# Order of the expert tiles in a fused two-layer kernel: the first token blocks are finished beside each layer's last tiles

### Which function is being tuned?

```python
    # x: 8 x 256 tokens, width 256
    x = _layernorm(x + _L0_attn_ref(x, ...))     # gated convolution mixer and MLP
    x = _layernorm(x + _L0_ffn_ref(x, ...))      # MoE: 32 experts (96 wide) with 16 small ones (128 wide), top 4
    x = _layernorm(x + _L1_attn_ref(x, ...))     # attention, 16 heads of 128, groups of 256 tokens
    x = _layernorm(x + _L1_ffn_ref(x, ...))      # MoE: 16 experts (176 wide), top 4, and a shared expert
    return x
...
        y = jnp.zeros_like(x)
        for e in range(N_EXPERTS):
            w_e = jnp.sum(jnp.where(topk_idx == e, topk_weight, 0.0), axis=-1)
            y = y + w_e[:, None] * _glu_ffn(x, gate_up_weights[e], down_weights[e])
        y = y + _glu_ffn(x, shared_gate_up, shared_down)
```

### What does the change do?

The tile tables are built in another order. The blocks in front (the first 1 in layer 0, the first 2 in layer 1) are "clear": every layer's last 9 (layer 0) or 16 (layer 1) tiles are full ones cut from the ends of the experts' lists, behind all rows of the clear blocks. The number of tiles stays. While these tiles run, SyncE loads the results of the clear blocks into buffers of their own, VectorE adds them (`sum_soon`, no TensorE), and GpSimd and ScalarE norm them. In layer 0 the transposes of block 0 for attention are issued in the loop's iteration of the last tile, and the loads of the other blocks follow `stores_done`. In layer 1 blocks 0 and 1 are also stored to the output in the loop; the part behind the loop is left with blocks 2 and 3. `tables_count` and `tables_tile` get more small VectorE operations, and a new `tables_use` with one more matmul and a wait for it stands between them.

```diff
-TAIL = tuple(range(2, N_BLK)) + (0, 1)
+CLEAR = (1, 2)
+N_END = (9, 16)
+for clear_, end_, e_ in zip(CLEAR, N_END, N_EXP):
+    assert end_ * P <= (N_BLK - clear_) * BLK * TOP_K - e_ * (P - 1)
+SOON = tuple(range(CLEAR[1]))
+TAIL = tuple(range(CLEAR[1], N_BLK))
...
+            yres = [sb(f"yres{i}", [P, TOP_K, D]) for i in range(4)]
...
+            def beside_0(j):
...
+                if j == TILES[0] - N_END[0] + 1:
+                    stores_done(sp, 0, TILES[0] - N_END[0])
+                    for t in range(TT):
+                        result_load(0, t)
+
+            def beside_1(j):
+                p = j - (TILES[1] - N_END[1]) - 2
+                if p == 0:
+                    stores_done(sp, 1, TILES[1] - N_END[1])
+                for t in {0: (0, 1), 1: (2, 3), 4: (4,), 5: (5,), 6: (6,), 7: (7,)}.get(p, ()):
+                    if t >= TT:
+                        sp.wait_ge(c_pair, t + 1)
+                    result_load(1, t)
...
+            def sum_soon(layer, t):
+                y, at, count = result(layer, t)
+                k = TT * layer + t + 1
+                dve.wait_ge(pl_in[at], 16 * count)
+                link(nc.vector.tensor_tensor(y[:, 0:2], y[:, 0:2], y[:, 2:4], ALU.add))
+                linked()
+                link(nc.vector.tensor_tensor(y[:, 0], y[:, 0], y[:, 1], ALU.add))
+                linked()
+                nc.vector.tensor_tensor(xt[:, t, 0:D], xt[:, t, 0:D], y[:, 0], ALU.add).then_inc(c_pair, 1)
+                dve.wait_ge(c_pair, k)
+                nc.vector.bn_stats(bst[:, t % TT], xt[:, t, 0:D]).then_inc(ln_st, 1)
+
+            def beside_0(j):
+                att_low(j)
+                for t in {5: (0,), 4: (1, 2), 3: (3,)}.get(TILES[0] - j, ()):
+                    sum_soon(0, t)
+                if j == TILES[0] - 3:
+                    ln_moments(("e", 0))
+
+            def beside_1(j):
+                t = j - (TILES[1] - N_END[1]) - 5
+                if 0 <= t < TT * len(SOON):
+                    sum_soon(1, t)
+                    if t % TT == TT - 1:
+                        ln_moments(("f", t // TT))
...
-            for t in range(TT):
-                first_sum(t)
-            for c in range(DC):
-                t_att(0, c, c)
+            def beside_0(j):
+                if j == TILES[0] - 1:
+                    for c in range(DC):
+                        t_att(0, c, c)
+
+            expert_pe(0, beside_0)
+            pe.wait_ge(y_ev, TILES[0])
...
+            def tables_use(layer):
+                n = N_END[layer]
+                first = float(TILES[layer] - n)
+                dve.wait_ge(pf_mm, 2 * layer + 1)
+                link(nc.vector.tensor_scalar(cut_e[:, 0:1], ps[0:NE, 7, 2:3], float(n), None, ALU.min))
...
+            def full_tiles(layer):
+                pe.wait_ge(cn_nt, 2 * layer + 1)
+                nc.tensor.matmul(ps[0:NE, 7, 2:3], incl, full_b[:], start=True, stop=True, skip_group_check=True).then_inc(pf_mm, 1)
...
-    for p in range(1, NT):
+    for p in range(1, TT * len(TAIL)):
         do(sums, p)
```

More of the change, by code:

```diff
@@ L140, in build_program @@
         slots = sb("slots", [P, NT, TOP_K], U32)
-        cnt_e = sb("cnt_e", [NE, 1])
+        clear_sum = sb("clear_sum", [P, NE], BF16)
+        cnt_e = sb("cnt_e", [NE, 2])
         gt_e = sb("gt_e", [NE, 16])
         nt_e = sb("nt_e", [NE, 1])
-        nt_b = sb("nt_b", [NE, P], BF16)
+        full_e = sb("full_e", [NE, 1])
+        full_b = sb("full_b", [NE, 1], BF16)
+        cut_e = sb("cut_e", [NE, 2])
+        use_e = sb("use_e", [NE, 2])
+        use_b = sb("use_b", [NE, 2, P], BF16)
         cnt = sb("cnt", [P, NE])
[L146 to L149, removed]
+        sel = sb("sel", [P, 4])
         ij = sb("ij", [P, 1])
-        oneh = sb("oneh", [P, NE])
-        cntj = sb("cntj", [P, 1])
         colj = sb("colj", [P, 3])
+        equal = eqk[:].rearrange("p t k e -> p (t k e)")
+        tab_v = equal[:, 0:4 * (NV + 1)].rearrange("p (r v) -> p r v", r=4)
+        base_v, rows_v, exp_v, end_v = [tab_v[:, i] for i in range(4)]
+        ind = equal[:, 4 * (NV + 1):5 * (NV + 1)]
+        oneh = equal[:, 5 * (NV + 1):5 * (NV + 1) + NV]
+        used_v = equal[:, 6 * (NV + 1):6 * (NV + 1) + NE + 1]
+        pick = wide[:, 0:4 * NV].rearrange("p (r v) -> p r v", r=4)
         xix = sb("xix", [P, P], U32)
@@ L182, in build_program @@
         shl = sb("shl", [P, N_SH, 3 * D], F32R)
+        with ExitStack() as phase:
+            stack.append(phase)
+            yres = [sb(f"yres{i}", [P, TOP_K, D]) for i in range(4)]
+            stack.pop()
         xh = [sb(f"xh{i}", [P, DC, BLK], F32R) for i in range(2)]
@@ L383, in build_program @@
             norms += [("a", b - 1)] * (b > 0) + [("e", b + 1)] * (b < LAST)
-        norms += [("a", LAST)] + [("f", b) for b in TAIL]
+        norms += [("a", LAST)] + [("f", b) for b in SOON + TAIL]
         n_rank = {n: i for i, n in enumerate(norms)}
@@ L390, in mix_split_done, with stores_done, early @@
                 eng.wait_ge(mix_lo_g, n - MIX_V)
-        def stores_done(eng, layer):
-            g1 = TILES[0] + (TILES[1] if layer else 0)
+        def stores_done(eng, layer, n=None):
+            g1 = (TILES[0] if layer else 0) + (TILES[layer] if n is None else n)
             for i in range(NY):
                 eng.wait_ge(y_st[i], 16 * len(range(i, g1, NY)))
-        def result(layer, t):
[L399 to L406, removed]
+        idle = [v[:] for v in yres]
+        soon = [dict(zip((2, 3, 4, 5), idle)), {0: pl[0][:], 2: idle[0], 3: xte[:].rearrange("p a (k d) -> p (a k) d", k=2), 4: idle[2]}]
+        def early(layer, t):
+            return tuple(soon[layer])[t % TT]
+        loads = [(0, t, early(0, t)) for t in range(TT * CLEAR[0])]
+        loads += [(0, t, t % 2) for t in range(TT * CLEAR[0], NT)]
+        loads += [(1, t, early(1, t)) for t in range(TT * CLEAR[1])]
+        loads += [(1, t, t % TT + TT * (t // TT % 2)) for t in range(TT * CLEAR[1], NT)]
+        def result(layer, t):
+            at = [(a, b) for a, b, _ in loads].index((layer, t))
+            i = loads[at][2]
+            buffer = soon[layer][i] if t < TT * CLEAR[layer] else res[i]
+            return buffer, i, sum(k == i for _, _, k in loads[:at + 1])
         def combined(eng, b):
@@ L526, in expert_tiles, with result_load @@
                         chunk(j)
-            def att_load(j):
+            def result_load(layer, t):
+                buffer, i, _ = result(layer, t)
+                sp.dma_start(buffer.bitcast(U32), y_of[:, t]).then_inc(pl_in[i], 16)
+            def beside_0(j):
                 if j % ATT_EVERY == 0 and j // ATT_EVERY < N_RAW_C:
@@ L533, in att_load, with results @@
                     sp.dma_start(raw, w_att[:, c * RAWW:(c + 1) * RAWW]).then_inc(raw_in, 16)
-            expert_tiles(0, att_load)
-            def results(layer, b):
+                if j == TILES[0] - N_END[0] + 1:
[10 more added lines that the diff above has]
+                    result_load(1, t)
+            expert_tiles(0, beside_0)
+            def results(b):
                 for t in range(b * TT, (b + 1) * TT):
[L538 to L541, removed]
+                    if t >= TT + 2:
                         sp.wait_ge(cb_dn[t % 2], (t - TT) // 2)
-                    if layer == 1 and TAIL.index(b) * TT + t % TT >= N_RES:
-                        sp.wait_ge(f_mm, TT + TAIL.index(b) * TT + t % TT - N_RES + 1)
-                    sp.dma_start(res[i].bitcast(U32), y_of[:, t]).then_inc(pl_in[i], 16)
+                    result_load(0, t)
             def share_load(i):
@@ L551, in _ @@
             stores_done(sp, 0)
-            results(0, 0)
-            results(0, 1)
-            results(0, 2)
+            results(1)
+            results(2)
             share_load(0)
-            results(0, 3)
+            results(3)
             share_load(1)
@@ L559, in _ @@
             sp.wait_ge(o_lo, N_BLK * HEADS)
-            expert_tiles(1)
+            expert_tiles(1, beside_1)
             stores_done(sp, 1)
+            sp.wait_ge(c_pair, TT * (1 + len(SOON)))
             for b in TAIL:
-                results(1, b)
+                for t in range(b * TT, (b + 1) * TT):
+                    result_load(1, t)
             sp.wait_ge(store, 16 * N_BLK)
@@ L606, in scatter, with expert_rows @@
                                                 xt[:, i].bitcast(U32), None).then_inc(scat[b], 16)
-            def expert_rows(layer):
+            def expert_rows(layer, beside):
                 g0 = TILES[0] if layer else 0
@@ L635, in expert_rows @@
                         gather(j + AHEAD)
+                    beside(j)
                     y_rows(j)
             def combine(t):
-                at, loads = result(0, t)
-                i, y, n = t % 2, res[at], (t - TT) // 2 * 2
-                pool.wait_ge(pl_in[at], 16 * loads)
+                y, at, count = result(0, t)
+                i, n = t % 2, (t - TT) // 2 * 2
```

(140 more changed lines are left out.)

52 lines of the change are left out of this document (20 added, 32 removed).

### What did one profiled run look like?

How to read it: one execution, slowest core, us unless ns; L and a number is a source line. 1 busy time by engine, 2 the same in 40 slices (tenths; PEclk the granted TensorE clock), 3 DMA queues, 4 the chain that set the end, 5 groups by cost and what they waited for, 6 DMA issues and landing times.

```text
span 1480.4 us, 23078 instructions
## 1 busy us (share of the span) xinstructions
PE 1291.0 (87%) x7316; PEld 1035.0 (70%) x7316; DVE 875.4 (59%) x2521; ACT 663.6 (45%) x1673; POOL 607.9 (41%) x596
## 2 busy tenths in 40 slices
PE   4798867189999999599999999989996789999995
PEld 3687766146555565499989899988996666666674
DVE  4556654335544544278778888888785444444443
ACT  5535522034433343256656666655664223333332
POOL 0421634756666675300021203412314327776743
PEclk9899988589999999799999999999998899999998
DMA  4100101569999897400010100100101149999966
GB/s 126 47 1 1 50 21 61 204 239 354 357 344 359 316 351 267 149 1 1 1 29 3 39 1 29 63 9 23 38 12 48 53 143 323 327 331 323 330 224 211
DMA packets 75239, 215.10 MB, mean 145 GB/s; under 512 B 13936, under 2 KB 35056, under 8 KB 75120
## 3 DMA queue, kind: packets, MB, share of 16 engines
q1 hardware_dynamic: 50160, 147.25, 27.8%
q0 software_dynamic: 22848, 64.28, 13.0%
q10 hardware_dynamic: 2112, 2.10, 0.4%
HBM read 170.97 MB, written 42.60 MB: 144 GB/s over the span
## 4 chain that ended last, share of the span: by engine, by line
PE 50%; POOL 14%; issue 13%; DVE 11%; DMA 6%; ACT 5%; POOLq 0%; SPq 0%; ACTq 0%; DVEq 0%
PE ps L468 27%; PE ps L1560 9%; PE ps L1583 5%; DMA xg<-xs,xix 4%; POOL xs L605 4%; POOL ys L623 4%; POOL xg L617 4%; PE ps L1646 3%; PE ps L1549 2%; PE ps L1572 1%; ACT pr L875 1%; DVE cacc L1011 1%; DVE smx L1298 1%; DVE bst L1041 1%; POOL yl L594 1%
## 5 line engine op out<-in xcount | busy, mean ns | idle before, releaser
L1560 PE MATMUL ps<-wg,xts 128*128 128x448 f32 (+1 forms) x696 | 297.0, 509 | 0.3 <-issue 0.3
L617 POOL DMA_INDIRECT xg<-xs,xix x174 | 167.4, 962 | 67.4 <-issue 53.3
L1583 PE MATMUL ps<-wg,ats 112*128 112x256 f32 (+1 forms) x696 | 191.0, 397 | 2.0 <-DVE ats L1238 1.0
L1583 PEld LDWEIGHTS ps<-wg,ats 112*128 112x128 f32 (+1 forms) x696 | 118.6, 190 | 97.2 <-DVE ats L1238 87.6
L575 POOL TENSOR_TENSOR rstd<-vin,half_c 128x4 f32<-128x4 f32 x16 | 16.4, 1022 | 379.7 <-DVE neg L1053 379.7
L605 POOL DMA_INDIRECT xs<-xt,slots x128 | 130.1, 1016 | 99.7 <-DVE slots L1137 62.6
L1238 DVE COPY ats<-ps 112x256 f32<-112x256 f32 (+1 forms) x174 | 73.5, 422 | 142.9 <-PE ps L1572 142.9
L623 POOL DMA_INDIRECT ys<-pl,yix x116 | 117.7, 1015 | 78.2 <-ACT pl L836 38.1
L821 ACT ACTIVATE sg<-ps 128x224 f32<-128x224 f32 (+1 forms) x174 | 59.0, 339 | 184.4 <-PE ps L1560 184.4
L875 ACT ACTIVATE pr<-ps,smx 128x256 f32<-128x256 f32 x256 | 117.4, 477 | 3.1 <-DVE smx L1300 3.0
L1560 PEld LDWEIGHTS ps<-wg,xts 128*128 128x128 f32 x696 | 106.4, 193 | 1.6 <-issue 1.3
(11 more groups left out here) (258 smaller groups left out, 3614.4 us busy)
## 6 DMA issues: line engine op xcount, KB each, us to landing
wg<-in_moe SPq DMA_DIRECT2D x95, 704.0 KB, 6.2
wg<-in_moe SPq DMA_DIRECT2D x79, 608.0 KB, 5.6
pl<-ys SPq DMA_DIRECT2D x18, 512.0 KB, 3.8
wg<-ys SPq DMA_DIRECT2D x14, 512.0 KB, 6.3
pl<-in_w_att SPq DMA_DIRECT2D x10, 512.0 KB, 7.7
mraw<-in_w_mix SPq DMA_DIRECT2D x7, 512.0 KB, 4.4
xg<-xs,xix POOLq DMA_INDIRECT x174, 5.2
xt<-in_x SPq DMA_DIRECT2D x4, 512.0 KB, 5.9
```

The lines of the kernel that those rows point to most:

```text
L617: pool.indirect_dma_start(xg[g % NX][:].bitcast(U32), None, xs, bass.IndirectOffsetOnAxis(ap=xix[:, j:j + 1], axis=0)).then_inc(xg_in[g % ...
L1560: mm = nc.tensor.matmul(ps[:, 2 + g % 2, 0:n], xts[g % 2][:, c], wg[g % NW][:, c * n:(c + 1) * n], start=c == 0, stop=c == DC - 1, skip_gr ...
L1583: mm = nc.tensor.matmul(ps[:, 6 + g % 2, 0:D], ats[g % 2][0:n, k], wg[g % NW][0:n, o + k * D:o + (k + 1) * D], start=k == 0, stop=k == 1, ...
```

### How long did it take before?

| | |
|---|---|
| median of 3 executions | 1482.99 us (1476.64 to 1487.77) |
| profiled execution | 1482.19 us, span 1480.4 us |
| PE busy | 1291.0 us (87%) |
| VectorE (DVE) busy | 875.4 us (59%) |
| ScalarE (ACT) busy | 663.6 us (45%) |
| GpSimd (POOL) busy | 607.9 us (41%) |
| DMA share of 16 engines, 560 to 580 us (layer 0's tiles) | 0.97 at 355 GB/s |
| PE busy and granted clock, 580 to 600 us | 12.34 of 20 us, 0.83 |
| PE busy and granted clock, 600 to 650 us | 39.28 of 50 us, 0.83 |
| DMA share, 1400 to 1420 us (layer 1's tiles) | 0.99 at 337 GB/s |
| DMA share, 1420 to 1440 us | 0.35 at 124 GB/s |

### What was predicted before the run?

Bound by a serial chain at two seams, by nearly always busy TensorE in the tile loops before them. Gains 23, 2 and 14.3 us (39 gross) less 18 us of costs: net 21, so 1462 us, range 1450 to 1475.

### Did it help?

Run time went down by 1.0%.

The changed kernel takes 1466.74 us (median of 7, 1458.77 to 1470.49) where the kernel before takes 1480.91 us (median of 7): the ratio is 0.9898, with a 95% interval of 0.9872 to 0.9923. That is about 15 us, or 1.0%, less. The forecast time of 1462 us is 4.7 us too low, and the range holds the measured time. Whether the gain is over 1%, the likeliest case of the forecast, is open: the interval lies on both sides. Runs of the changed kernel alone lie up to 12 us apart, so an entry of 1 or 2 us in it can be chance.

The account below looks back on a forecast made before the run.

Parts of the forecast that it names:

- the likeliest case of the forecast: Whole kernel: faster by over 1%, chance 0.72.
- Layer 0's seam: Between layer 0's last tile and attention's first product: work moves beside the tiles, removing some 23 us of TensorE's gap.
- The clock at attention's start: Attention's first six products: TensorE's clock should stay up without the gap before them, 2 us more gained.
- The end: Behind layer 1's tiles: two of four equally spaced blocks fall away, removing 14.3 us.
- VectorE's work on the sums: Tile loops: each tile with a sum grows by about 0.8 us, costing 7 us in layer 1 and 5 in layer 0.
- moments and norms: Tile loops: moments and the norm on ScalarE stall another 2 us.
- Waiting for the loads: Tile loops, DMA queues nearly full: VectorE would wait some 3 us for the first tiles of a block.
- The tables: Before layer 1's tiles: the longer tables cost 1 to 2 us.
- The rival that was named: Tile loops: delayed weights and gathers hold TensorE 3 to 4 us at each of 12 sums; 1489 us, no own chance.

### Why was the prediction right on the direction and too large on the gain?

**The main cause of the outcome.** The gain of 1.0% is what is left of 43 us after 24 us of cost, by two traces that lie 19.2 us apart (15 us by the repeated runs): work that stood alone in two gaps now stands in tile loops in which TensorE has hardly any slack (before the change it was busy 19.77 of the 20 us from 560 to 580 us). The last 16 tile steps of the two layers took 22.9 us longer, because VectorE's sums and their loads held TensorE up. Almost all of the net gain comes from layer 0's seam, where TensorE's gap between the last expert tile and attention fell from 25.0 to 2.2 us. With the change made in layer 0 alone the kernel took 0.9909 of the time before, against 0.9898 with both layers (intervals 0.9876 to 0.9941 and 0.9872 to 0.9923, so a share of some us for layer 1 is not excluded). In layer 1 the shorter end (51.0 to 34.6 us from the last tile's copy) is nearly paid for by the 14.4 us that the last 11 tile steps grew.

**Layer 0's seam, forecast at 23 us: right.** Measured 22.8, from the last tile's copy to attention's first product. The forecast counted from a scaling at 590.0 us that belongs to the tile before the last (the last tile's is at 592.1), and took off 2 us for the transposes, which in the changed kernel took 1.0 us and stand ahead of the last copy, in the loop's loss. That these came out even is luck. It also said that TensorE has almost nothing to do in this gap; in fact it added block 0's results there for 7.75 us, and the change removes that by giving the adds to VectorE.

**The clock at attention's start, forecast at 2 us: right.** Its first twelve products took 3.04 us instead of 5.36. Before, TensorE had waited for 13.7 of the 25 us in front of them (7.1 + 5.1 + 1.5, for a load, the norm and a split) and began attention at the lower of its two clocks (1.2 GHz). That is 2.3 us. Attention as a whole was 3.9 us shorter; the cause of the other 1.6 us stays open.

**The end, forecast at 14.3 us: too small.** Measured 16.3. The distance from block to block was taken as fixed. But before the change GpSimd computed the next block's half sum between two norms, and TensorE's sum and VectorE's add waited for it, as the chain of the kernel before shows:

```profile
1453.46 1.22 POOL wg L702
...
1454.82 1.12 PE ps L1814 x4
...
1455.96 1.24 DVE xt L1407
```

The change computes all half sums ahead of the norms. The second block's add now follows TensorE directly, 24.5 us behind the last tile's copy instead of 26.5.

**VectorE's work on the sums, forecast at 12 us, with 2 us for moments and norms: about right, if the waits are taken away first.** With the result loads replaced by earlier ones of other data, so that no sum waits, the last tile steps still lost 14.6 us (5.9 in layer 0, 8.7 in layer 1). With the adds left out as well, 4.1 us were left for statistics, moments, norms and transposes. One sum is 2.0 us of VectorE, a tile leaves it about 1.4 us idle, and the copy of the next tile comes behind the sum because the engine works in program order.

**Waiting for the loads, forecast at 3 us: the step that failed.** It cost 8.3 us (22.9 - 14.6), and 14.1 us by the kernels without the adds (18.2 - 4.1). The forecast said 3 us for the first tiles of a block and has them in its sum once; three blocks are finished beside the tiles, and VectorE stood still once at each, for 3.0, 2.2 and 2.8 us, 8.0 us in all. A result tile of 512 KB took a median of 9.1 us to land beside the tiles, where the DMA share was already 0.97 before the change, not the 3.8 us of loads in attention, and the loads were issued about three tiles (8 us) before their sums. Each stall held TensorE with it, for 3.9, 3.2 and 3.2 us. After two of the three TensorE ran the next matmuls at the lower clock (in layer 1 four matmuls in 2.08 us instead of 1.13, granted clock 0.80 over that stretch), a cost that the sum did not have at all. The Trainium skill, DMA: Bandwidth & Descriptors, under Specifications, puts the ceiling of a core's fabric at 435 GB/s. The changed kernel moved 402 GB/s in the 10 us from 1390 us, which agrees with such a ceiling and leaves little room under it.

**Waits and work are not two separate bills.** With the adds left out the waits for loads grew from 8.0 to 12.4 us, and the loss fell only to 18.2 us in the trace; with the waits taken away it fell to 14.6; with both gone it fell to 4.1. Each cause alone keeps most of the loss, since an engine that is done earlier waits longer. So the waits' share is 8.3 us when they are removed first and 14.1 when second, the adds' 4.7 and 10.5: in these traces the waits are the larger in either order, against a forecast of 3 us for them and 12 for the work. The repeated runs put the two single removals at 9 us each and the pair at 14, and differences between such kernels are uncertain by some 6 us (an estimate from the intervals of the two ratios), so which of the two is larger stays open; that no third cause of size remains is shown by one trace, with 4.1 us left.

**The tables, forecast at 1 to 2 us: slightly low.** Between the same two matmuls of the routing and of the shared expert's second block, the kernel before took 20.5 us and the changed one 22.8. TensorE's timeline, before and after:

```profile
1166.57 0.23 PE L1510 MATMUL ps<-msk,bits 128*128 128x128 bf16 x1 [4.61 <-DVE msk L1104]
...
1187.11 0.45 PE L468 MATMUL ps<-shh,atth 128*128 128x256 f32 x1 [1.85 <-DVE xt L1395]
```

```profile
1146.34 0.23 PE L1625 MATMUL ps<-msk,bits 128*128 128x128 bf16 x1 [4.61 <-DVE msk L1174]
...
1169.15 0.36 PE L501 MATMUL ps<-shh,atth 128*128 128x256 f32 x1 [1.85 <-DVE xt L1510]
```

**The sum.** Forecast: 39 us gained, 18 lost, 21 net. The traces: 43.0 gained, 24 lost, 19.2 net; the repeated runs: 15. That the traces' net came so near is luck in part: gains 4 us and losses 6 us above the forecast largely cancelled. The rival that was named, weights and gathers delayed by the loads so that every sum stops TensorE for 3 to 4 us, came true at three sums of the twelve only (3.9, 3.2 and 3.2 us), and there through late result loads: beside the sums of the changed kernel TensorE waited for VectorE and not for weights. Only with the loads moved ten tiles ahead did it wait for weights once, for 2.0 us.

### What carries over to other kernels?

Work moved from a gap into a loop is paid by the engine that has to take it in its program order: compare one piece (2.0 us here) with the idle time that one iteration leaves that engine (1.4 us), not with its busy share. Take the landing time of a load from a stretch with the same DMA share as the one into which it is moved, and with as many such loads in flight (9.1 us beside the tiles, against 3.8 us in attention), issue it that far ahead, and count the wait for every block that is moved. A seam in which the bounding engine waits for 14 of 25 us, and adds for 8 more what another engine can add, was worth the trade here; a chain that is merely one of several blocks long (16.3 us here, for 14.4 us in the loop) may not be.

### What did the runs show of the hardware?

A stall in a tile loop brought TensorE to the lower of its clocks for the matmuls that followed in some cases and not in others, and its length alone did not decide it. In the kernel before, a wait of 3.2 us for gathered rows near 480 us was followed by the lower clock. In the changed kernel stalls of 3.88 us (layer 0) and 3.23 us (layer 1) were followed by the lower clock (in layer 1 four matmuls took 2.08 us instead of 1.13), but one of 3.22 us, 16 us earlier in layer 1, was not, nor was one of 2.3 us in layer 0. With the loads ahead a stall of 2.1 us in layer 0 was (2.07 us for four), while in layer 1, where the stalls behind VectorE were at most 1.7 us, the granted clock stayed at 1.00 throughout the last tiles.
